# The second chunk of a graph aggregation summed whole in fp32, without splitting into fp16 halves

## The edit

Before, chunk 0, the first four pieces of chunk 1 and the last two of every chunk are summed whole. After it, all 16 pieces of chunk 1 are, and the first split piece is the first of chunk 2. 94 split pieces become 84. The low halves of h0 (eight operations of VectorE) are made in natural order at slots 16 to 27, and TensorE waits for them one by one in chunk 2; the high halves follow the same order on ScalarE. The first chunk's recurrent unit gets a table of steps of its own, `FIRST_STEP`, whose entries are the same as those of `STEP`. The values of chunk 0's layer 1 inputs wait for one low half instead of all eight.

```diff
-WHOLE, FIRST_WHOLE = 2, 4
+WHOLE, FIRST_SPLIT = 2, 2 * NPC
...
-HALVES_ORDER = (2, 3, 4, 5, 6, 0, 1, 7)
-LOW_HALVES_AT = {16: 2, 18: 3, 20: 4, 22: 5, 24: 6, 25: 0, 26: 1, 27: 7}
+LOW_HALVES_AT = {16: 0, 18: 1, 20: 2, 22: 3, 24: 4, 25: 5, 26: 6, 27: 7}
...
+FIRST_STEP = {
...
+}
...
+def steps(g):
+
+    return FIRST_STEP if g == 0 else STEP
...
-        s = max(s + SPACING, NPC * (t // R + 1) + STEP["keys turned"] + LAG)
+        s = max(s + SPACING, NPC * (t // R + 1) + steps(t // R)["keys turned"] + LAG)
...
-    AT = {step: {NPC * (g + 1) + STEP[step]: g for g in range(NCH - 1)} for step in STEP}
+    AT = {step: {NPC * (g + 1) + steps(g)[step]: g for g in range(NCH - 1)} for step in STEP}
...
     def whole(n):
 
-        return n < NPC + FIRST_WHOLE or n % NPC >= NPC - WHOLE
+        return n < FIRST_SPLIT or n % NPC >= NPC - WHOLE
...
             if g == 0:
-                act.wait_ge(s_h0lo, NCH)
+                act.wait_ge(s_h0lo, 1)
...
-        for g in HALVES_ORDER:
+        for g in range(NCH):
             h0_high(g)
...
         def h0_low(g):
-            dve.wait_ge(s_h0hi, HALVES_ORDER.index(g) + 1)
+            dve.wait_ge(s_h0hi, g + 1)
...
         def aggregate(n):
             c, k = n // NPC, n % NPC
             slot = splits(n) % SPLIT
-            if c == 1 and k % (R // H) == 0:
-                pe.wait_ge(s_h0lo, HALVES_ORDER.index(k * H // R) + 1)
-            if c == 2 and k == 0:
-                pe.wait_ge(s_h0lo, NCH)
+            if c == 2 and k % (R // H) == 0:
+                pe.wait_ge(s_h0lo, k * H // R + 1)
```

More of the change, by code:

```diff
@@ L34 @@
 NORM_INV_MAX = 0.7071
+FIRST_STEP = {
+    "h turned": -3, "hT": -2, "sums taken": -3, "msg product": 2, "msgT": 1, "r, z and hn products": 3,
+    "r, z and hn": 4, "reset part": 4, "in product": 4, "candidate's argument": 5, "candidate": 7, "kept part": 7,
+    "gru turned": 8, "residual": 8, "centred": 9, "norms": 11, "invert": 11, "h1": 12, "keys turned": 14,
+    "keys high": 12, "keys low": 12, "norms kept": 11,
+}
 STEP = {
```

## The program it belongs to

```python
N, D = 4096, 128
h = relu(layernorm(x))
# layer 0: gated graph network
agg = adj @ h                                    # 4096x4096 @ 4096x128, fp32
msg = relu(agg @ W_msg.T + b_msg)
x = x + gru_cell(msg, h, W_ih, W_hh, b_ih, b_hh)
# layer 1: attention over the same graph
h = relu(layernorm(x))
cos = beta * (h @ h.T) / (norm(h) @ norm(h).T + 1e-7)
P = softmax(cos + (1 - adj) * -1e9, axis=1)
x = x + P @ h
```

## The kernel as it stood

| what | value |
|---|---|
| median of 3 runs | 337.47 us (337.28 to 339.4) |
| profiled execution, its own time | 339.16 us |
| its span on the slowest core, core 3 (all: 330.0 to 337.3) | 337.3 us |
| TensorE busy, share of span | 302.8 us, 90% |
| VectorE busy | 265.5 us, 79% |
| ScalarE busy | 202.8 us, 60% |
| TensorE waits between 60 and 90 us, in order | 1.39, 3.72, 1.51, 0.65 us |
| granted TensorE clock, 60-70, 70-80, 80-90, 90-100 us | 1.00, 0.83, 0.89, 0.94 |
| transfers, 60-70, 70-80, 80-90, 90-100 us | 270, 211, 107, 223 GB/s |

### Profiler output for the unedited kernel

How to read it: one execution, slowest core, us unless ns; L and a number is a source line. 1 busy time by engine, 2 the same in 40 slices (tenths; PEclk the granted TensorE clock), 3 DMA queues, 4 the chain that set the end, 5 groups by cost and what they waited for, 6 DMA issues and landing times.

```text
span 337.3 us, 5105 instructions; the slowest of 8 cores (330.0 to 337.3 us)
## 1 busy us (share of the span) xinstructions
PE 302.8 (90%) x1269; PEld 156.2 (46%) x1269; DVE 265.5 (79%) x579; ACT 202.8 (60%) x360; POOL 0.8 (0%) x7
## 2 busy tenths in 40 slices
PE   0759999859799999999999999999989999999881
PEld 0224444324344564465546554564445644534651
DVE  3377998997879879797988698779788798767772
ACT  1134914734789458856895678657586688355460
POOL 0000000000000000000000000000000000000000
PEclk9969999998799999999999999999999999999997
DMA  5999899973099738983699359992998389700000
GB/s 117 275 319 336 296 281 319 321 264 125 21 312 287 275 126 239 311 322 126 204 277 360 159 155 305 302 344 71 299 318 326 127 251 315 306 3 0 1 3 35
DMA packets 10976, 74.49 MB, mean 221 GB/s; under 512 B 1472, under 2 KB 1472, under 8 KB 2240
## 3 DMA queue, kind: packets, MB, share of 16 engines
q1 hardware_dynamic: 10656, 74.13, 67.7%
q10 hardware_dynamic: 288, 0.00, 0.0%
HBM read 73.86 MB, written 0.26 MB: 220 GB/s over the span
## 4 chain that ended last, share of the span: by engine, by line
PE 60%; DMA 15%; DVE 11%; issue 6%; ACT 5%; DVEq 1%; SPq 0%; ACTq 0%
PE ps L894 17%; DMA adj_ring<-adj_t 11%; PE ps L916 10%; PE ps L910 7%; PE ps L912 7%; PE ps L911 7%; PE ps L1031 6%; DMA xs<-x_nodes 4%; PE ps L881 3%; DVE split_lo L621 2%; PE ps L1026 1%; PE ps L1024 1%; PE ps L1025 1%; DVE stats L689 1%; ACT h_then_values_and_ones L480 1%
## 5 line engine op out<-in xcount | busy, mean ns | idle before, releaser
L621 DVE SCALAR_TENSOR_TENSOR split_lo<-adj_ring,split_hi 128x1024 f16<-128x1024 f32 x94 | 112.8, 1221 | 19.7 <-ACT split_hi L397 15.7
L397 ACT ACTIVATE split_hi<-adj_ring 128x1024 f16<-128x1024 f32 x94 | 96.2, 1049 | 19.8 <-DMA adj_ring<-adj_t 16.1
L910 PE MATMUL ps<-split_hi,h_hi 128*128 128x512 f16 x188 | 71.9, 382 | 0.0
L912 PE MATMUL ps<-split_hi,h_lo 128*128 128x512 f16 x188 | 71.8, 382 | 0.0
L911 PE MATMUL ps<-split_lo,h_hi 128*128 128x512 f16 x188 | 71.8, 382 | 0.0
L894 PE MATMUL ps<-adj_ring,h_then_values_and_ones 128*128 128x512 f32 x104 | 48.8, 607 | 0.0
L894 PE MATMUL ps<-mask_ring,h_then_values_and_ones 128*128 128x512 f32 x32 | 19.5, 780 | 14.8 <-ACT h_then_values_and_ones L387 14.8
L912 PEld LDWEIGHTS ps<-split_hi,h_lo 128*128 128x128 f16 x188 | 18.5, 98 | 22.6 <-issue 0.8
L910 PEld LDWEIGHTS ps<-split_hi,h_hi 128*128 128x128 f16 x188 | 18.6, 99 | 22.3 <-issue 6.2
L911 PEld LDWEIGHTS ps<-split_lo,h_hi 128*128 128x128 f16 x188 | 18.5, 99 | 21.7 <-issue 5.2
L894 PEld LDWEIGHTS ps<-adj_ring,h_then_values_and_ones 128*128 128x128 f32 x104 | 19.2, 196 | 18.7 <-issue 18.7
(11 more groups left out here) (122 smaller groups left out, 346.5 us busy)
## 6 DMA issues: line engine op xcount, KB each, us to landing
adj_ring<-adj_t SPq DMA_DIRECT2D x60, 1024.0 KB, 8.5
mask_ring<-adj_t SPq DMA_DIRECT2D x8, 1024.0 KB, 13.5
xs<-x_nodes SPq DMA_DIRECT2D x2, 512.0 KB, 13.8
xs<-x_nodes SPq DMA_DIRECT2D x1, 768.0 KB, 17.2
wT<-weights_t SPq DMA_DIRECT2D x1, 448.0 KB, 8.1
xs<-x_nodes SPq DMA_DIRECT2D x1, 256.0 KB, 3.2
out_nodes<-own_max_in_two SPq DMA_DIRECT2D x1, 256.0 KB, 2.0
bias<-biases ACTq DMA_DIRECT2D x1, 3.5 KB, 3.4
```

The lines of the kernel that those rows point to most:

```text
L397: nc.scalar.activation(split_hi[:, splits(n) % SPLIT, :, :], piece(n), ACT.Copy, scale=A_SCALE).then_inc(s_hi, 1)
L621: nc.vector.scalar_tensor_tensor(out=split_lo[:, slot, :, :], in0=piece(n), scalar=A_SCALE, in1=split_hi[:, slot, :, :], op0=ALU.mult, op1 ...
L910: nc.tensor.matmul(AGG[c % 2], lhsT=h0_hi[:, j, :], rhs=hi, start=j == 0, stop=False)
L912: last = nc.tensor.matmul(AGG[c % 2], lhsT=h0_lo[:, j, :], rhs=hi, start=False, stop=j == NT - 1)
```

## Timing with the edit

The edit saved 1.1% of the run time.

The changed kernel takes 334.75 us (median of 4 runs, 334.27 to 336.01); the kernel before, beside it, 338.32 us (337.28 to 339.4). The ratio is 0.9889, 95% interval 0.9861 to 0.9916. A second measurement of both on another chip gave 0.9867 (0.9824 to 0.9911), with medians of 330.76 us against 336.1; the ratio weighs all runs, one of them at 333.4, and isn't the quotient of the medians (0.984). So the change makes the kernel about 1.1 to 1.3% faster by the ratios, 3.6 to 5.3 us by the medians.

The account below looks back on a forecast made before the run. VectorE's lateness was taken to hold up TensorE between the first two message products; 35.5 us of work, 1 of waits and 1.5 for late splits make 38.0, 4.9 less, so 337.5 - 4.9 = 332.6 us, between 329.8 and 336.8.

Parts of the forecast that it names:

- The mechanism: Between first two message products: TensorE waits on the recurrent unit's chain through late VectorE; the change removes 12.2 us there.
- 4.3 us for fp32: Second chunk, TensorE: ten pieces summed whole at 1.72 us instead of split at 1.29 add 4.3 us.
- 35.5 us of work: TensorE's own work between the first two message products after the change, up from 31.2 us.
- 1 us of waits, kept for z: Same stretch: about 1 us of TensorE waiting stays for gate z, as three activations in a row end it.
- 1.5 us for late splits: Same stretch: 1.5 us for the third chunk's first pieces, as ring slots come free later and splits have less lead.
- the gain should reach the end: After the second message product TensorE bounds and transfers have room, so all 4.9 us reach the kernel's end.
- The way to the other side: Unit's chain is latency, or late transfers starve third-chunk splits; waits stay, 4.3 us added: 341.8 us; over 1% slower, 0.10.

## Review

### Why the prediction was right, and where it was off

The forecast was 332.6 us, 4.9 us less; 334.75 us were measured, 3.6 us below the kernel before beside it (1.1%, and 1.3% on a second chip). The mechanism was right, the size at the end too large.

**The main cause.** In the second chunk the splitting held up the recurrent unit's chain, mostly in VectorE's queue: ten splits of 1.22 us each stood there between the steps of the unit, and TensorE waited 3.72 us before the turning of dT alone, with stretches at 1.2 GHz after the waits. The chain of waits before, as it nears dT:

```profile
69.08 0.60 DVE h_lo L609
69.67 0.28 DVE split_lo L621
...
70.73 1.22 DVE split_lo L621
71.95 0.61 DVE dT L676
```

With the splits gone the stretch between the first two message products went from 43.0 us (mean of eight cores, 41.8 to 45.0) to 37.3 on every core. When ten operations of VectorE of the same size were put back into the changed kernel, which waited for no transfer and served nobody, the wait for dT came back (2.5 to 3.9 us), the stretch went to 41.9 us in the mean, and the kernel was 0.4% faster than before instead of 1.1 to 1.3%. So in the changed kernel VectorE's time alone is worth 4.6 of the 5.7 us.

The forecast named VectorE alone. The rest fits ScalarE's queue, by the traces. Before, the gate r stood behind a split that waited for its transfer, on all eight cores, and TensorE waited 1.1 to 2.6 us for the gate z; with ScalarE's splits gone that wait is on no core, with VectorE's time put back or not. When only VectorE's splitting was taken out of the kernel before, ScalarE's splits and the waits for z (1.4 to 2.8 us) stayed: the kernel became 1.2% faster, but the stretch went only to 40.3 us. Most of its stretches behind took 35.0 us, so it gave less back; that its total equals the change's doesn't show that the whole gain was VectorE's. ScalarE's splits weren't taken out alone, so their price isn't shown.

**What TensorE pays.** The forecast charged 4.3 us for fp32 (ten pieces of 1.72 us for 1.29) and reckoned 35.5 us of work plus 1 us of waits, kept for z, and 1.5 us for late splits. Measured were 37.3 us with 1.3 us of waits: the work was right within 0.5 us. The terms beside it were misplaced: no wait for z was left, since it had been ScalarE's split in front of the gates and not the gates themselves; 1.1 us stood before the turns of the queries and keys; and late splits cost 0.2 us in this stretch. As a price the 4.3 us mislead. The kernel with fp16 pieces and VectorE light took 40.3 us in the mean, more than with fp32. It waited 4.8 to 7.5 us, and on the core that took longest its clock fell to means of 0.83 and 0.66 in two 10 us windows. Of these waits the one for the norms (2.2 us on every core) is the unit's own latency: about 12 us from dT's turn to theirs with either kind of piece, which the longer products fill but for 0.45 us. In the changed kernel the granted clock is 1.00 in every 10 us window of the stretch, on all cores. The Trainium skill, TensorE: Matmul & The Clock Gate, Part 1, says that the gate goes by how busy the engine has been; the traces agree, the low clocks stand behind waits and are gone with them. Not every such wait brings one: with VectorE light, a core with 6.4 us of waits had 1.00 in the two windows and was through in 38.6 us, where another with 6.0 took 43.1.

**The step that failed: "the gain should reach the end".** The late core of each pair sets the time. These cores were 5.0 us ahead at the second message product and 2.7 us at the end. That 5.0 meets the forecast 4.9 with some luck: their stretch was 5.4 us shorter, and they came to it 0.4 us later. Of the 2.3 us between, about 1.0 goes in the third chunk's stretch (second to third message product). There the forecast had seen the mechanism (a ring slot comes free only when TensorE has summed a whole piece, so loads come later and ScalarE stands behind one) and set 1.5 us aside for it, but inside the first stretch, where it cost 0.2 us. It fell into the stretch after: ScalarE waited 1.3 to 1.9 us for a transfer on the late cores with the gate r behind it, and the stretch took 36.1 to 36.6 us on late cores, 35.2 on early ones. With the first six loads of that chunk at half their bytes no split waited and it was 35.2 on all; in an execution on a later chip, where one core waited over 0.8 us (1.06), it was 35.7 on that core and 35.2 on the others. The Trainium skill, Perfetto Trace Analysis, section Tensor Engine Instruction (MATMUL, LD_WEIGHTS), calls the execution queues of ScalarE and VectorE strictly first in, first out; that is what is seen here, a gate that is ready and stands behind a split that isn't.

The rest wasn't in the forecast at all: about 0.4 us in the stretches behind on the late cores, and about 1.0 in the tail. The stretches take 35.2 us or a little more where they took 35.0 (early cores: 0.9 us over five stretches and the short last one). All runs with chunk 1 in fp32 show such increases, with and without VectorE's time put back, while the two runs with split pieces stay at 35.04 to 35.05 us on most cores. In one stretch, the third to the fourth message product, the trace shows what is behind the 0.13 us. VectorE on core 7, before and after:

```profile
153.14 0.16 DVE L728 TENSOR_TENSOR norm_u<-ln_va,ln_y 128x4 f32<-128x4 f32 x1
153.40 0.16 DVE L729 SCALAR_TENSOR_TENSOR logit_scale_of_keys<-norm_t,ln_y 128x4 f32<-128x4 f32 x1
```

```profile
145.98 0.15 DVE L738 TENSOR_TENSOR norm_u<-ln_va,ln_y 128x4 f32<-128x4 f32 x1
146.59 0.16 DVE L739 SCALAR_TENSOR_TENSOR logit_scale_of_keys<-norm_t,ln_y 128x4 f32<-128x4 f32 x1 [0.46 <-DVE norm_u L738]
```

The second operation starts 0.61 us behind the first instead of 0.26, in this chunk and no other, on cores 3, 4 and 7 of all four profiles with this work on VectorE; the splits behind it come 0.33 us later, counted from the message product, and one piece of TensorE 0.13 us. With VectorE's time put back and with split pieces there is no pause at this place. What makes it isn't known.

The tail behind the last message product was about 25 us on three late cores instead of 24, and 24.3 on the others. The 25 go with a granted clock below full in it. The dip isn't peculiar to the change: kernels with split pieces had the same dip in other executions (means of 0.73 to 0.78 with tails of 24.2 to 24.9 us), and the changed one had it on one core of eight on a later chip. The window of the tail that shows it, core 0 after (same columns, clock third from the end):

```profile
314.40:320.40 6.00, 3.77 (x12) 1.85 (x11) 4.21 (x26) 2.70 (x8) 0.00 (x0) 0.75 0.01 3
```

and the same part on core 3 before:

```profile
318.60:324.60 6.00, 3.77 (x13) 1.88 (x13) 4.07 (x25) 2.89 (x9) 0.00 (x0) 1.00 0.02 4
```

What lets the clock fall there in some executions isn't known.

**The order of the low halves.** The forecast gave it no time, only said that they are no longer needed in this chunk. With the old order put back into the changed kernel the ratio was 0.9869, with the new one 0.9867; an effect of up to about 0.3% isn't excluded by these runs. Natural order put into the kernel before did make it 0.6% faster, but one of the eight operations had moved from slot 25 to slot 17 with it; whether the order or the slot did that stays open.

**The way to the other side.** That the waits would stay as pure latency, with 4.3 us on top (341.8 us), didn't come: the waits for dT and z went with the splits, and the latency before the norms, which is the unit's own, takes up part of the 4.3 us.

### What to carry to other kernels

Before putting a price on a costlier form of work for one engine, look whether that engine waits in the same stretch for another that the cheaper form loads: here the cheap form of the matmul, with the splits that it needs, cost more time than the dear one. Look at every queue that the cheaper form loads; here there were two, and the one that the forecast gave no weight, ScalarE's, held the gates. Judge the gain at a fixed piece of work on every core, then follow it to the end on the cores that set the time. And when a buffer is freed later than before, look for the cost one stage on, in an engine whose queue puts ready work behind a late transfer.

### What the runs showed of the hardware

- Taking work off VectorE alone didn't make TensorE's stretch its own work: with fp16 pieces the waits and the granted clock (0.66 in one window) left 40.3 us where some 31 us of matmuls and turns were to be done. With 4.3 us more TensorE work and no splits on ScalarE it was shorter (37.3 us).
- With about the same waits (6.0 and 6.4 us) two cores of one execution took 43.1 and 38.6 us for the stretch; the first had a granted clock of 0.83 and 0.66 in windows where the second had 1.00.
- A transfer that kept ScalarE waiting for up to 0.81 us cost TensorE at most 0.1 us in the third chunk; waits of 1.06 to 1.93 us cost it 0.4 to 1.4 us, through the gate behind the split.
- Within a pair the spans differ by up to 10 us (334.5 and 324.9, 333.2 and 323.4). Before the change it was 3.7 to 7.0. Between the first two message products the early cores then lost part of their lead (mean 43.2 us on early cores, 42.8 on late ones); after it every core takes the same 37.3 us there, and the late cores lose more behind it.
